# Q and K of an attention kernel as pairs of float32r parts, interleaved by transfers, with a new order of the steps in a turn

### What is the reference?

```python
def mha(q, k, v):                       # self: 256 keys; cross: 120 keys
    qh, kh, vh = (t.reshape(B, -1, H, d) for t in (q, k, v))      # H = 16, d = 16
    scores = jnp.einsum('bqhd,bkhd->bhqk', qh, kh) / jnp.sqrt(d)
    attn = jax.nn.softmax(scores, axis=-1)
    return jnp.einsum('bhqk,bkhd->bqhd', attn, vh).reshape(B, Nq, C)
# full layer:  x += gate * proj(mha(LN(x)));  x += proj(mha(x', context));  x += gate * mlp(LN(x))
# layer 1:     x += proj(mha(adaLN(x), adaLN(context)))
```

### Which lines change?

The weights' and biases' columns of Q and K are reordered, so that a partition of the projection's output belongs to head e (0 or 1 of a pair) and feature d as row 2d + e. ScalarE writes Q (and K) rounded to float32r, VectorE the rest as a second float32r part. Transfers from SBUF to SBUF lay the two parts of one head into alternate rows of its own 32: Q as (high, low), K as (high, low) and as (high of K under low of Q, crosswise). Two float32r products per head then replace one float32 product, in S and in T. The masks and the masked copies of K are gone. Since SBUF is tight, G and F share the probs and o_turned buffers, V has 17 columns a head instead of 32, and the MLP's gates have one buffer. TURN and WITH_L1 are new, with E one turn later, and F21 is cut in two halves.

```diff
 TURN = """
-F.S0 G.M E.H0 R.C E.RES
-F.S1 E.H1 P.LN P.RES
-F.S2 E.H2 A.PR
-F.S3 F.X E.H3 R.KV
-G.T0 F.M R.N E.F20 R.A
-G.T1 G.PV0 G.O0 P.Q R.RES
-F.T0 G.PV1 G.O1 P.K p.N
-F.T1 F.PV0 R.LN p.A
-F.T2 F.PV1 F.O0 R.Q c.NC c.AC
-F.T3 F.PV2 B.PR e.N
-g.S0 F.PV3 F.O1 e.A P.V
-g.S1 g.X E.F21 e.LN
+F.S0 f.PV3 f.O1 E.H0
+F.S1 E.H1 P.V P.RES
+F.S2 E.H2 P.LN
+F.S3 F.X E.H3 A.PR
+G.S0 F.M B.PR R.N E.RES
+G.S1 G.X E.F20 R.A e.N
+F.T0 P.Q R.C e.A R.RES
+F.T1 F.PV0 R.LN G.M e.LN p.N
+G.T0 F.PV1 F.O0 P.K p.A
+G.T1 G.PV0 G.O0 R.Q c.NC
+F.T2 G.PV1 G.O1 E.F21a E.F21b c.AC
+F.T3 F.PV2 R.KV
 P.ld c.ld P.gld E.gld P.ST
...
-AHEAD = {"P": 1, "p": 2, "F": 0, "A": -1, "R": -1, "c": 0, "g": -1, "G": -2, "B": -2, "e": -2, "E": -3,
-         "1R": -4, "1G": -5, "1B": -6}
+AHEAD = {"P": 1, "p": 2, "F": 0, "f": -1, "A": -1, "R": -1, "c": 0, "G": -2, "B": -3, "e": -3, "E": -4,
+         "1R": -5, "1G": -6, "1B": -6}
-L1_TURNS = (2, 22)
+L1_TURNS = (3, 22)
...
+            def lay_q(r, m, n):                                   # on SP, 4 transfers
+                sp.wait_ge(q_parts_ready[r].sem, q_parts_ready[r].after(m, n))
+                t_psum[r].wait_before(sp, m, n, len(q[r]))
+                q_now = buffer(q, r, m, n)
+                for e in range(2):
+                    for part in range(2):
+                        sp.dma_start(q_now[part:P:2, :, e, :], q_parts[e:P:2, part, :, :]).then_inc(q_laid, 16)
+            def lay_k(r, m, n):                                   # 6 transfers
...
+                    sp.dma_start(k_now[0:P:2, :, :, e, :], k_parts[e:P:2, :, :, 0:width]).then_inc(k_laid, 16)
+                    sp.dma_start(k_now[1:P:2, 0, :, e, :], k_parts[e:P:2, 1, :, 0:width]).then_inc(k_laid, 16)
+                    sp.dma_start(k_now[1:P:2, 1, :, e, :], k_parts[e:P:2, 0, :, 0:width]).then_inc(k_laid, 16)
...
-            def masked_keys(r, m, n, src, key, first, width):
+            def low_parts(parts, high, ready, r, m, n, src, key, first, width):
+                dve.wait_ge(high[r].sem, high[r].after(m, n))
                 for c in range(KC):
                     last = nc.vector.scalar_tensor_tensor(
-                        out=buffer(k_one, r, m, n)[:, :, c, :],
-                        in0=src[:, c * width:(c + 1) * width].unsqueeze(1).to_broadcast([P, 2, width]),
-                        scalar=col(m, key, first + c), in1=mask[:, :].unsqueeze(2).to_broadcast([P, 2, width]),
-                        op0=ALU.add, op1=ALU.mult)
+                        out=parts[:, 1, c, 0:width].bitcast(F32R), in0=src[:, c * width:(c + 1) * width],
+                        scalar=row_col(m, key, first + c), in1=parts[:, 0, c, 0:width], op0=ALU.add, op1=ALU.subtract)
...
-                elif step == "Q":
+                elif step in ("Q", "K", "KV"):                    # on ScalarE
...
+                    if jobs.index((f, m, n)) > 0:
+                        act.wait_ge(laid, 16 * moves * jobs.index((f, m, n)))
...
-                        last = nc.scalar.activation(buffer(q, f, m, n)[:, c, :], ps[:, c * NT:(c + 1) * NT],
-                                                    ACT.Identity, bias=col(m, "qkv" if r == "P" else "q", c))
+                        last = nc.scalar.activation(parts[:, 0, c, 0:width].bitcast(F32R),
+                                                    ps[:, c * width:(c + 1) * width], ACT.Identity,
+                                                    bias=row_col(m, key, first + c))
...
                     if u == 0:
-                        pe.wait_ge(q_ready[r].sem, q_ready[r].after(m, n))
-                        pe.wait_ge(k_ready[r].sem, k_ready[r].after(m, n))
+                        pe.wait_ge(q_laid, q_laid_after(r, m, n))
+                        pe.wait_ge(k_laid, k_laid_after(r, m, n))
+                    tile, chunks, width = (u % 2, (u // 2,), NT) if r == "F" else (u, range(KC), S)
+                    for c in chunks:
+                        for e in range(2):
+                            for two in range(2):
                                 for g in range(GROUPS):
...
+                                    last = mm(score[:, col0:col0 + width],
+                                              q_now[at, c, e, tile * P:(tile + 1) * P].bitcast(F32R),
+                                              k_now[at, two, c, e, :].bitcast(F32R), start=two == 0, stop=two == 1)
...
-                            mm(score[0:keys, g * BANK + one * NT:g * BANK + (one + 1) * NT],
-                               k_now[at, one, c, tile * P:tile * P + keys], q_now[at, c, :],
-                               start=True, stop=False)
+                        for two in range(2):
...
+                                mm(score[0:keys, g * BANK + e * NT:g * BANK + (e + 1) * NT],
+                                   k_now[at, two, c, e, tile * P:tile * P + keys].bitcast(F32R),
+                                   q_now[at, c, e, :].bitcast(F32R), start=two == 0, stop=False)
```

More of the change, by code:

```diff
@@ L56 @@
 WITH_L1 = """
[L57 to L73, removed]
+F.S0 f.PV3 f.O1 E.H0 1R.NC
+F.S1 E.H1 P.V P.RES 1R.N 1R.AC
+F.S2 E.H2 P.LN 1R.A
+F.S3 F.X E.H3 A.PR 1R.RES
+1G.S0 F.M 1R.LN P.Q R.N E.RES
+1G.S1 1G.X B.PR 1R.C R.A
+G.S0 E.F20 R.RES e.N
+G.S1 G.X P.K 1G.M e.A
+1G.T0 G.M E.F21a p.N
+1G.T1 1G.PV0 1G.O0 E.F21b p.A
+F.T0 1G.PV1 1G.O1 1R.Q
+F.T1 F.PV0 1R.KV
+G.T0 F.PV1 F.O0 1B.PR
+G.T1 G.PV0 G.O0 R.LN R.C e.LN
+F.T2 G.PV1 G.O1 R.Q
+F.T3 F.PV2 R.KV
+P.ld 1R.ld c.ld P.gld E.gld P.ST
 """.split()
[L75 to L78 removed]
+AHEAD = {"P": 1, "p": 2, "F": 0, "f": -1, "A": -1, "R": -1, "c": 0, "G": -2, "B": -3, "e": -3, "E": -4,
+         "1R": -5, "1G": -6, "1B": -6}
+WORD_AHEAD = {"P.ld": 3, "c.ld": 1, "1R.ld": -3, "P.gld": 1, "E.gld": -3, "P.V": 0, "P.RES": 0, "P.ST": -4}
 FULL_LAYERS = [m for m in range(LAYERS) if FULL[m]]
 CROSS = "RGB"
[L82 to L85 removed]
+L1_TURNS = (3, 22)
+ROLE = {"p": "P", "f": "F", "c": "R", "e": "E", "1R": "R", "1G": "G", "1B": "B"}
+RING_STEPS = ("LN", "C", "Q", "K", "V", "KV", "M", "PR", "H0", "H1", "H2", "H3", "F20", "F21a",
               "ZT", "ZC", "ZM", "ZG")
@@ L115, in sequence @@
     first = turn(-1, nb)
[L116 to L123, removed]
+    turns = [turn(-3, nb) + [("Z", 0, "ZL", 0)], turn(-2, nb)]
+    turns[1] += [("W", 0, "load", 0), ("Z", 0, "ZT", 0), ("Z", 0, "ZC", 0)]
+    turns.append(behind([e for e in first if e[2] not in transfers], "LN", [("Z", 0, "ZM", 0), ("W", 0, "self", 0)]))
+    turns[2] += tables(0)[2:] + [e for e in first if e[2] in transfers]
+    turns.append(behind(behind(turn(0, nb), "S0", tables(1) + [("W", 0, "cross", 0)]), "S3", tables(2)))
+    turns.append(behind(turn(1, nb), "S0", tables(3)))
+    orders = {3: (1, "cross")}
+    for f, m in list(enumerate(FULL_LAYERS))[1:]:
+        orders[f * nb - 1], orders[f * nb + 1] = (m, "self"), (m, "cross")
+    for i in range(2, len(FULL_LAYERS) * nb + 4):
+        turns.append(behind(turn(i, nb), "S1", [("W", *orders[i], 0)]) if i in orders else turn(i, nb))
+    steps = [e for now in turns for e in now]
     out, at = [], 0
@@ L129, in sequence @@
             at += 1
+        elif step == "F21b":
+            here = next(b for br, bm, bs, bn, b in reversed(out) if (br, bm, bs, bn) == (r, m, "F21a", n))
+            assert all(b != here for br, bm, bs, bn, b in out[[e[:4] for e in out].index((r, m, "F21a", n)) + 1:])
         out.append((r, m, step, n, here))
@@ L209, in build_program @@
         cp_bias = {FULL[0]: sb("cp_bias", [P, D])[:, :], FULL[1]: room[:, 9 * D:10 * D]}
-        rows = sb("rows", [36, P])
-        cols = [sb(f"cols{m}", [P, 36]) for m in range(LAYERS)]
+        cols = [sb(f"cols{m}", [P, 2, 36]) for m in range(LAYERS)]
         mods = [sb(f"mods{m}", [P, nb, 8]) for m in range(LAYERS)]
@@ L218, in build_program @@
         context += [room[:, i * D:(i + 1) * D] for i in (10, 11)]
-        gate_now = {r: [sb(f"gate_now_{r}{i}", [P, 2, D]) for i in range(2)] for r in "PE"}
+        gate_now = {r: [sb(f"gate_now_{r}{i}", [P, 2, D]) for i in range(b)] for r, b in (("P", 2), ("E", 1))}
         tiles = {"P": TT, "R": TT, "E": TT, "C": 1}
@@ L226, in build_program @@
         x_hat = {r: sb(f"x_hat_{r}", [P, t, D]) for r, t in tiles.items()}
+        rows, ordered_rows = (x_hat["C"][0:36, 0, i * P:(i + 1) * P] for i in range(2))
         x_t = {r: sb(f"x_t_{r}", [P, KC, NT]) for r in "PRE"}
         context_t = sb("context_t", [P, KC, S])
[L230 to L233, removed]
+        q = {r: [sb(f"q_{r}{i}", [P, KC, 2, NT]) for i in range(2)] for r in "FG"}
+        k_two = {"F": [sb(f"k_F{i}", [P, 2, KC, 2, NT]) for i in range(2)],
+                 "G": [sb(f"k_G{i}", [P, 2, KC, 2, S]) for i in range(3)]}
+        q_parts = sb("q_parts", [P, 2, KC, NT])
+        k_parts = sb("k_parts", [P, 2, KC, NT])
+        v_one = {"F": [sb("v_self", [P, TT, H, HD + 1])], "G": [sb(f"v_ctx{i}", [P, H, HD + 1]) for i in range(3)]}
         row_max = {r: sb(f"row_max_{r}", [P, TT, GROUPS, PAIRS]) for r in "FG"}
@@ L236, in build_program @@
```

(131 more changed lines are left out.)

167 lines of the change are left out of this document (85 added, 82 removed).

### What does the profiler show before the change?

The page is one execution under the profiler, slowest core; times in us unless marked ns, Lnnn a source line. Parts: engine busy times, 40 slices in busy tenths (PEclk is TensorE's granted clock), DMA queues, the critical chain, the costliest instruction groups (busy, mean ns, idle before and its releaser), DMA issues.

```text
span 2825.5 us, 64163 instructions
## 1 busy us (share of the span) xinstructions
PE 2711.5 (96%) x27518; PEld 2010.7 (71%) x27518; DVE 1773.9 (63%) x3287; ACT 1177.4 (42%) x1537; POOL 452.2 (16%) x461
## 2 busy tenths in 40 slices
PE   6899999999999999999999999999999999999997
PEld 5566777777777777776777777777777777777776
DVE  3556677666666676666566666656666666666652
ACT  0234444444444444444344444444444444444442
POOL 0111111211111111111111111111111111111111
PEclk7889999999999999999999999999999999999999
DMA  4200000000000100010000000010010000000000
GB/s 146 69 27 16 16 16 16 16 18 16 16 13 11 35 7 27 31 37 11 11 20 11 13 17 11 9 33 29 29 35 23 19 15 27 14 20 21 15 16 16
DMA packets 43963, 66.83 MB, mean 24 GB/s; under 512 B 4018, under 2 KB 27508, under 8 KB 43684
## 3 DMA queue, kind: packets, MB, share of 16 engines
q1 hardware_dynamic: 43684, 62.74, 7.0%
HBM read 58.34 MB, written 4.39 MB: 22 GB/s over the span
## 4 chain that ended last, share of the span: by engine, by line
PE 76%; DVE 15%; ACT 5%; issue 3%; POOL 0%; DMA 0%; SPq 0%; POOLq 0%; DVEq 0%; ACTq 0%
PE score L1062 12%; PE ring L1121 12%; PE ring L1000 10%; DVE row_max_F L752 8%; PE score L1033 8%; PE o_acc L1090 7%; PE ring L1102 7%; PE ring L1112 6%; ACT probs_F L882 5%; DVE row_max_G L752 4%; PE score L1042 3%; PE score L1067 3%; PE ring L901 2%; PE ring L1016 2%; PE ring L1019 1%
## 5 line engine op out<-in xcount | busy, mean ns | idle before, releaser
L752 DVE TENSOR_REDUCE row_max_F<-score 128x8 f32<-128x2048 f32 x192 | 439.9, 2291 | 183.2 <-PE score L1033 183.2
L882 ACT ACTIVATE probs_F<-score 128x2048 f32<-128x2048 f32 x192 | 360.4, 1877 | 190.0 <-PE score L1067 190.0
L882 ACT ACTIVATE probs_G<-score 120x2048 f32<-120x2048 f32 x128 | 240.3, 1877 | 364.0 <-PE score L1067 364.0
L1112 PE MATMUL ring<-x_t_E,w_fc 128*128 128x256 f32 x1536 | 377.7, 390 | 3.2 <-ACT x_t_E L840 3.2
L1121 PE MATMUL ring<-w_fc,h_t 128*128 128x256 f32 x1536 | 358.9, 387 | 1.0 <-ACT h_t L892 1.0
L1112 PEld LDWEIGHTS ring<-x_t_E,w_fc 128*128 128x128 f32 x1536 | 278.0, 190 | 79.1 <-issue 48.6
L1121 PEld LDWEIGHTS ring<-w_fc,h_t 128*128 128x128 f32 x1536 | 288.3, 192 | 45.7 <-ACT h_t L892 1.4
L892 ACT ACTIVATE h_t<-ring,cols 128x256 f32<-128x256 f32 x384 | 160.9, 470 | 375.4 <-PE ring L1112 373.4
L752 DVE TENSOR_REDUCE row_max_G<-score 128x16 f32<-128x1920 f32 x128 | 275.4, 2152 | 18.9 <-PE score L1042 18.9
L1062 PE MATMUL score<-q_F,k_F 32*128 32x256 f32 x3072 | 242.5, 400 | 28.6 <-ACT probs_F L882 27.6
L1033 PE MATMUL score<-k_F,q_F 32*128 32x256 f32 x3072 | 226.7, 410 | 19.9 <-DVE row_max_F L752 8.9
(11 more groups left out here) (134 smaller groups left out, 3839.5 us busy)
## 6 DMA issues: line engine op xcount, KB each, us to landing
gate_now_P<-gate_rows SPq DMA_DIRECT2D x48, 256.0 KB, 3.4
gate_now_E<-gate_rows SPq DMA_DIRECT2D x48, 256.0 KB, 3.7
x<-in_x_dram SPq DMA_DIRECT2D x16, 256.0 KB, 4.6
out_dram<-x SPq DMA_DIRECT2D x16, 256.0 KB, 2.2
context<-in_ctx_dram SPq DMA_DIRECT2D x32, 120.0 KB, 3.3
room<-in_ctx_dram SPq DMA_DIRECT2D x32, 120.0 KB, 2.4
w_fc<-in_L_xcond_fc_w_dram SPq DMA_DIRECT2D x2, 1024.0 KB, 11.8
w_fc<-in_L_xcond_mlp_w_dram SPq DMA_DIRECT2D x2, 1024.0 KB, 5.6
```

Of the source, the lines that this page charges most:

```text
L752: nc.vector.tensor_reduce(dst, src, AX.X, ALU.max).then_inc(row_max_ready[r].sem, 1)
L882: nc.scalar.activation(probs[r][v % 2][0:keys, :, :], score[0:keys, :].rearrange("p (h q) -> p h q", h=2 * GROUPS), ACT.Exp, scale=SCALE). ...
L1112: last = mm(ps[:, c % 2 * NT:(c % 2 + 1) * NT], w_fc1[:, k, c * P:(c + 1) * P], x_t[r][:, k, :], start=k == 0, stop=k == KC - 1)
```

### What were the times without the change?

| | |
|---|---|
| time, median of 3 runs | 2828.93 us (2828.63 to 2830.22) |
| the profiled execution's own time | 2827.29 us |
| span in its profile | 2825.5 us |
| PE (matmul) busy | 2711.5 us, 96% |
| PEld (weight load) busy | 2010.7 us, 71% |
| DVE busy | 1773.9 us, 63% |
| ACT busy | 1177.4 us, 42% |
| DMA | 66.83 MB in 43963 packets |
| chain that ended last | PE 76%, DVE 15%, ACT 5%, issue 3% |
| mean granted TensorE clock | 0.985 |

### What was expected?

The prediction took TensorE to bound the kernel. From 2829 us it took 330 for cheaper score steps and added 60 given back, about 2560, put at 2570 us, range 2470 to 2690.

### What happened to the run time?

The edit saved 2.8% of the run time.

The changed kernel takes 2749.47 us (four runs, 2744.89 to 2759.04) against 2828.78 us: a ratio of 0.972, 95% interval 0.971 to 0.974. That is 79 us off, where 259 were forecast; the time lies above the stated range. The profiled execution took 2759.04 us, with a span of 2757.3 us; it is the slowest of the four, so sums from its trace come out some 10 us above the median.

The account below looks back on a forecast made before the run.

Parts of the forecast that it names:

- That TensorE bounds the kernel: Whole kernel: TensorE is busy 96% of the span, the chain is 76% PE; shorter score steps take 330 us off it.
- The price of a score step: S and T steps: self S 1.08 to 0.48 us, T 1.31 to 0.72, cross S 0.2 us less; 330 us in all.
- That most of the saving would be seen: In each line of TURN, 1.8 to 3.9 us of other products behind a score step keep most VectorE and ScalarE work hidden.
- ScalarE's backlog at the exponentials: Exponentials beside the new K copies show in places; together with VectorE's backlog 1 us a turn, 50 us.
- What is given back: Time added against the saving: 50 us for VectorE's and ScalarE's backlog, about 10 for the extra turn; 60 in the sum.
- backlog of VectorE and ScalarE: Behind shorter score steps, row maxima, V, low parts, exponentials and K copies show in places: 1 us a turn, 50 us.
- the extra turn: One more turn at the end of the run, sparsely filled, costing about 10 us.
- The rival of late transfers: Laying of parts: 10 us each stalls ScalarE's exponentials, 7 us a turn, 364 us more, about 2930 us; slower 0.08.
- The share of the transfer engines: Laying transfers move some 170,000 packets, load the engines to about a third, and each lands slots ahead of its reader.

### Why the direction was right and the time 180 us too low

The time is the sum of two effects, both measured. The cheaper products bring 176 us: with float32 products in their place and all else as changed, the kernel took 2925.31 us. The rest costs 97 us: 39 us for the new order (put alone on the kernel before, it gave 2867.31 us) and 58 us for the parts, which here stands for making and laying them, the buffers given up for them and the reordering of the weights. Together: 79 us faster. The forecast of 2570 us missed in three places: the products save less by the rows (114 us), less of that is seen (40 us), and more is given back (26 us).

**That TensorE bounds the kernel and gains from fewer passes: right for the plain turns only.** Each of the 25 turns without a layer 1 job went from 51.37 to 47.97 us. Each of 17 turns with one went from 64.99 to 64.90 us.

**The price of a score step: the step that failed most.** An S step makes the scores for the row maxima, a T step makes them again for the exponentials. The forecast took a step as its rounds of four products side by side, 0.12 us each, so 0.48 us for a self-attention S step and 0.72 for a T step, and summed to 330 us. The changed trace has 0.67 and 0.92. With one product per head instead of two (the kernel then took 2636.36 us), a T step took 0.68 us. The three agree with 0.12 us a round plus 0.20 us once a step. So does the kernel before: its T step began with 0.64 us for two rounds of float32 records, and the next two took 0.43. A float32 round is thus 0.215 us and 0.20 us is the start, which did not shrink. Only the shortest step is off: an S step of two rounds took 0.51 us where this sum gives 0.44. The forecast left the start out of the new step and in the old one. With cross S steps at 1.07 us instead of 1.17, the rows give 192 x 0.41 + 320 x 0.39 + 128 x 0.10 = 216 us. That is 114 of the 180 us missing. (192, 320 and 128 are the counts of self S, T and cross S steps.) The Trainium skill's page "TensorE: Matmul & The Clock Gate", section "Single matmul latency", has a constant part of about 166 ns in the latency of one matmul at full clock, which is bf16 on the full array. The 0.20 us here is near it; no run shows that it is the same thing.

**That most of the saving would be seen: right for the plain turns, wrong for those with layer 1.** Of those 216 us 176 were seen; the other 40 are missing too. A plain turn has 4.2 us of them by the rows, and the difference between float32 and float32r products is 3.80 us. A turn with layer 1 has 5.2 us by the rows; between the same two runs TensorE's busy time fell by 3.8 us a turn and the turn by only 2.84. In such a turn of the changed kernel TensorE waits at both ends, where VectorE is busiest, and is full in the middle; columns are length, then the busy time of PE, PEld, DVE, ACT and POOL, PE clock, DMA share and GB/s. The first and last rows hold S steps, the middle one T steps:

```profile
954.00:974.00 20.00, 17.05 (x209) 14.20 (x208) 15.99 (x31) 5.79 (x13) 6.39 (x6) 1.00 0.08 27
974.00:1003.00 29.00, 28.97 (x384) 20.07 (x376) 16.14 (x39) 20.09 (x23) 2.07 (x2) 1.00 0.27 83
1003.00:1019.00 16.00, 14.20 (x121) 10.90 (x115) 15.29 (x25) 5.73 (x12) 2.48 (x3) 1.00 0.33 96
```

VectorE is busy 15.29 of 16 us in the last, and 16.14 of 29 in the middle. The eight S steps of such a turn, each with a reduction of over 2 us, stand in a row. That alone is not new: the old order had seven in a row, and the eighth after one T step. What is new is how full VectorE is meanwhile. First the kernel before, seven reductions (21.20 of 28.30 us, 75%), then the changed one, seven of its eight (24.00 of 28.10 us, 85%):

```profile
1077.60:1105.90 28.30, 27.59 (x244) 21.41 (x244) 21.20 (x25) 9.33 (x18) 5.53 (x5) 1.00 0.00 1
1008.80:1036.90 28.10, 24.17 (x248) 19.71 (x246) 24.00 (x38) 7.17 (x17) 8.88 (x9) 1.00 0.19 58
```

The timeline shows how a reduction comes late: its product was started at 1011.15, but VectorE, in its order, first did other jobs' work.

```profile
1011.01 0.68 DVE L832 TENSOR_TENSOR v_self<-ring,v_bias 128x512 f32<-128x512 f32 x1
1011.15 0.74 PE L1153 MATMUL score<-k_F,q_F 32*128 32x256 f32 x16 [0.37 <-DVE row_max_F L858]
1011.61 0.74 DVE L718 BATCH_NORM_STATS2 stats_R<-x 128x6 f32<-128x256 f32 x2
...
1012.39 0.25 DVE L723 BATCH_NORM_AGGREGATE mean_var_R<-stats_R 128x2 f32<-128x6 f32 x2
1012.67 0.17 DVE L726 TENSOR_SCALAR var_eps_R<-mean_var_R 128x2 f32<-128x2 f32 x1
1012.75 0.41 DVE L733 TENSOR_SCALAR x_hat_C<-room,mean_var_C,rstd_C 120x256 f32<-120x256 f32 x1
1013.08 2.28 DVE L858 TENSOR_REDUCE row_max_F<-score 128x8 f32<-128x2048 f32 x1
...
1015.42 0.74 PE L1153 MATMUL score<-k_F,q_F 32*128 32x256 f32 x16 [1.16 <-DVE row_max_F L858]
```

Halving the reductions took 105 us off the changed kernel and 57 off the kernel before, in the turns with layer 1 64 against 19: this shows that the change made VectorE a bound there. Each part of the change adds to it. TensorE's waits for row maxima in those 17 turns were 12.6 us before, 25.1 with the new order alone, 48.2 with the parts too but float32 products, and 63.5 in the changed kernel. The Trainium skill's page "TensorEngine Tiling (Array Packing)", section "PSUM Bottleneck", warns that after a fourfold speedup of TensorE the copy out of PSUM may become the bottleneck, and advises using both ScalarE and VectorE for it. This case agrees at a much smaller speedup: the halved reductions, which read the score tile, were worth 57 us before and 105 after.

**A wait for ScalarE, which the forecast did not see.** It expected ScalarE's backlog at the exponentials. In the changed kernel TensorE waited 38.5 us for max_t_G, ScalarE's copy of the turned row maxima of cross-attention, which the first T step of cross-attention needs; in the kernel before it never waited for that. With the new order alone the wait was already 20.8 us, nearly all of it in the plain turns, 0.8 us each. With the parts a further 17.2 us came in the turns with layer 1. The halved reductions left it as it was (38.6 us). The copy takes 0.39 us, but in ScalarE's order it stands behind an exponential and two copies of another job:

```profile
1809.00 1.88 ACT L994 ACTIVATE probs<-score 128x2048 f32<-128x2048 f32 x1
...
1810.78 1.01 ACT L946 ACTIVATE x_t_R<-ring,cols 128x256 f32<-128x256 f32 x2
...
1811.68 0.39 ACT L983 ACTIVATE max_t_G<-ring 128x256 fp32r<-128x256 f32 x1
...
1812.21 0.50 PE L1175 MATMUL score<-q_G,k_G 32*120 32x256 f32 x8 [1.03 <-ACT max_t_G L983]
```

What an earlier place for this copy would give back was not tried.

**The clock, not in the forecast.** The mean granted clock fell from 0.985 to 0.968. In the turns with layer 1 it went from 1.00 to 0.98 and in the turns ahead of them from 0.89 to 0.83; in the plain turns it stayed at 1.00. In this stretch, in turns with layer 1, TensorE was busy 17.14 of 20 us and ran part of the time at the lower of its two levels (1.2 for 2.4 GHz):

```profile
1210.00:1230.00 20.00, 17.14 (x160) 14.09 (x161) 14.79 (x22) 3.95 (x10) 5.70 (x5) 0.83 0.25 80
```

The same microseconds of the kernel before, whose turns stand elsewhere by then, so that the work is not the same:

```profile
1210.00:1230.00 20.00, 19.84 (x165) 15.53 (x165) 13.93 (x16) 7.21 (x15) 4.14 (x4) 1.00 0.31 92
```

The stretch from 954 to 974 us above, with TensorE busy 17.05 us, stood at 1.00 all the same. With the row maxima over half of the keys the clock came back to 0.982. So a wait for VectorE is paid twice: as idle time, and as slower products. The halved reductions change no product, and of the 113 us between the two profiled executions 70 are idle time and 43 TensorE's busy time. TensorE's busy time fell by 174 us from before to changed although the rows take 216 off it, and with the halved reductions it was 2494.3 us, 217 below before.

**What is given back: 97 us where about 70 were put down.** The forecast had 50 us for backlog of VectorE and ScalarE, 10 for the extra turn, without a row behind them, and rounded up by 10. The end of the run, behind the last row maxima of a full layer, grew by 31 us with the order alone and by 26 in the changed kernel. The parts' 58 us lie in the turns with layer 1 (36 us, from 1116.2 to 1151.7 us) and at the start (23 us); plain turns lost nothing (51.82 to 51.77 us each). In the turns with layer 1 the 36 us are TensorE's idle time, and the trace books them on the two waits told above: 23 us more for row maxima and 17 for max_t_G. VectorE's busy time rose by 62 us from before to changed and ScalarE's by 76. Which of the parts' pieces costs the 58 us was not tried alone.

**The rival of late transfers: it did not happen.** The forecast's other side was that each laying of the parts takes 10 us and holds up ScalarE. A transfer of parts lands 1.9 to 2.5 us after its issue (medians of its kinds), at most 4.2. TensorE waited for one only twice, 7.6 us in all, and ScalarE never. The share of the transfer engines was forecast at a third and is 23.5%.

### What carries over to other kernels?

Price a shortened step as start plus rounds: take two sizes of the same step from the trace and solve for both, for the start stays when the rounds get cheaper. Before counting a saving of the bounding engine, add up the second engine's work in each half of the loop, not over the whole loop; here VectorE was busy 67% of the span and yet 96% of the stretch where the row maxima stood in a row. When an order is made anew, run it alone on the old arithmetic: here it cost 39 us that the faster products hid. Look through the new waits one by one as well, the small copies too: one of 0.39 us, late in its engine's order, held TensorE for 38.5 us in all.

### What did the runs show of the hardware?

- Four products on 32 rows each, side by side, with 256 columns: 0.12 us a round in float32r and 0.215 us for a round of the records of float32 products, of which each product has two. So four heads take 0.24 us with two float32r products each, against 0.43 us with one float32 product. With 120 columns the gain nearly vanishes: 32 records took 1.07 us in float32r against 1.17 in float32. With one product per head, 16 records took 0.66.
- The records of weight loads into different groups of 32 rows overlap: 16 of 128 columns took 0.54 us in all, 34 ns each, while one record lasts 184 ns (median).
- Transfers from SBUF to SBUF of 128 KB landed in 2.1 us (median), and one took the issuing engine about 0.6 us.
- Idle time of TensorE also cost busy time, through the granted clock: with halved reductions the first fell by 70 us and the second, for the same products, by 43 (clock 0.968 to 0.982); in the kernel before by 34 and 20 us (0.985 to 0.991).
